# Giving each expert result half of its residual row, so that the end adds two parts in place of three

## The chip, the cores and the metric

One core of a Trainium2 chip runs the whole program. The metric is device microseconds of one execution, the median of several. The engines are TensorE (PE in the rows, with its weight loads as PEld), VectorE (DVE), ScalarE (ACT), GpSimd (POOL) and SyncE (SP, which only issues DMAs here).

## The reference

Two residual blocks over 8 graphs of 1024 tokens with 128 features, all in float32. The first normalises the rows, multiplies by the graph's adjacency matrix (plus epsilon on the diagonal) and runs two dense layers; the second is a mixture of 8 experts, of which each token takes the best 2.

```python
x = x + gnn(layernorm(x), adj)      # x1 from here on
#   agg = eps*xn + adj @ xn;  h = silu(rmsnorm(agg @ W1 + b1, w));  h @ W2 + b2
x = x + ffn(layernorm(x))
#   scores = xn2 @ Wg.T + bg;  the two best, softmax over the two
#   sum over the two e: p_e * (relu(xn2 @ W1[e].T + b1[e]) @ W2[e].T + b2[e])
```

## The kernel before, in words

The first part goes over sixteen groups of 512 tokens, two per graph, written out one after the other; `step(g, ...)` exists for each engine, and each engine works on several groups at once: adjacency product of group g, hidden layer of g-1, second layernorm and choice of experts for g-2, scatter of the rows of g-3. Products in float32 run as three passes over a high and a low part; ScalarE makes the high part (L745), VectorE the low one (`low_part`, L1077), TensorE multiplies (L499 to L501). VectorE also scales half of the hidden rows (`scale_hidden`, L1123), takes statistics, normalises the rows (`normed_rows`, L1115), and chooses the experts in small operations (`best`).

GpSimd does, in this order in each group: the layernorm-2 factors of g-2 (`ln2_factors`, L935 and L936), the rms factors of g-1 (same lines), the epsilon additions on the adjacency of g+1 (L949), in even groups `x_plus_b2` (L954) over the graph's rows, then eight indirect DMAs that scatter the rows of g-3 to the experts' places in DRAM (`scatter_rows`, L963, each followed by a small memset, L968), and in even groups the layernorm-1 factors for the next graph (L940 to L943). A row is written with three extra columns: where the result has to go, the gap of the two scores, and whether it is the first or the second choice. After group 15 the last scatters, factors and the table of tiles follow, each engine with its own written order.

The second part goes over 71 tiles of 256 rows, each of one expert, also written out, with a stage of its own for t, t-1 and t-2: SP loads the tile's rows (`slot`, L441) and its expert's weights (L449) up to four ahead; TensorE transposes the rows (L688), runs layer 1 in three passes and layer 2 (L709); ScalarE and VectorE make high and low parts (L870, L1305) and two relus each (L879, L1323); VectorE makes the share of the softmax (L1311 to L1316). For tile t-2 VectorE adds the bias to layer 2's result (`yb`, L1330), ScalarE multiplies it by the share (`ye`, L888), and GpSimd scatters the two halves to `parts` (L1034): the low-numbered expert's result of a token into the first half, the other's into the second. `ye` has four buffers, `yb` two.

At the end SP loads the first parts (L478) into eight free places as soon as these have landed, and then the second parts (L483). VectorE adds first (L1338) and second (L1340) parts to `x_all`, which has held x1 since the first part, chunk by chunk, and SP stores each chunk (L486).

`Order` is the kernel's way to let an engine wait for its own last instruction: `link(ins)` counts a semaphore up behind the instruction and waits for it.

Of the kernel before, what the change touches and what calls it, by code (L numbers as in the profile page):

```python
# [29 lines left out]
P = 128  # L30
# [3 lines left out]
def build(nc, x, adj, eps, W1, b1, rms_w, W2, b2, Wg, bg, F1, fb1, F2, fb2, out):  # L34
# [18 lines left out]
    ROW = D + 3  # L53
# [20 lines left out]
    with ctx:  # L74
# [64 lines left out]
        pause = sb("rest_of_pool", [P, P])  # L139

# [54 lines left out]
        ye, yb = block_of[0:4], block_of[4:6]  # L195
# [65 lines left out]
        s_row2 = sem("rows_second_ready")  # L261
        s_xT = sem("xn2_transposed")
# [37 lines left out]
        s_yb = sem("biased_result_ready")  # L300
# [15 lines left out]
        low_part_in = [chunk(siluT[:, 2 * i:2 * i + 2, :].rearrange("p c t -> p (c t)")) for i in range(2)]  # L316
        low_part_in += [chunk(r[:, :, :, :].rearrange("p c t d -> p (c t d)")[:, 0:CH * D]) for r in rows]
        low_part_in += [xn[:, :, :], chunk(aggT[:, :, :].rearrange("p s t -> p (s t)").bitcast(FP32))]
        low_part_in += [chunk(f[:, 3 * CH * D:4 * CH * D]) for f in flat]
        assert TPB == CH and len(low_part_in) == NCH  # L320
# [61 lines left out]
        def _(sp):  # L382
# [47 lines left out]
            def load_rows(t, k, first):  # L430
                wait(sp, s_eT, t - 3)
                wait(sp, s_goes, t - 3)
                wait(sp, s_share, t - 3)
                if t == 0:
# [9 lines left out]
            def load_weights(t, k, expert):  # L444
# [3 lines left out]
                wait(sp, s_yb, t - 3)  # L448
# [28 lines left out]
            for n in range(NCH):  # L477
                sp.dma_start(low_part_in[n], parts_t[:, 0, n * CH:(n + 1) * CH, :]).then_inc(s_low[n], 16)  # L478
# [15 lines left out]
        def _(pe):  # L494
# [188 lines left out]
            def tile(t, k):  # L683
# [17 lines left out]
                if live(t, 2):  # L701
# [3 lines left out]
                    wait(pe, s_yb, u - 1)  # L705
# [11 lines left out]
        def _(act):  # L717
# [148 lines left out]
            def tile(t, k):  # L866
# [23 lines left out]
            second_part(act, tile, 2)  # L890


        @block.gpsimd
        def _(pool):
            order = Order(pool, s_pool, 6)
# [84 lines left out]

            def step(g, par, b):
                order.step((g + 1) * 6)
                if has(g, 3):
                    pool.wait_ge(s_dest, g - 2)
                    pool.wait_ge(s_row2, g - 2)
                if has(g, 2):
                    ln2_factors(g - 2)
# [380 lines left out]
```

## Time and profile before

| | us |
|---|---|
| median of three runs (660.05, 666.8, 666.24) | 666.24 |
| the profiled execution's own time | 663.75 |
| its span, first to last instruction | 662.0 |

The span lies 1.75 us under the execution's own time. All rows below are of that one execution, with times in us from the start of its span. The TensorE clock that was granted has a mean of 0.961 of full speed.

### The profile page before, as it was taken

To read this page: it belongs to the slowest core of one execution; us is meant where nothing else is said; L and a number is where in the kernel's file an instruction comes from. 1 tells how busy PE (TensorE), PEld (TensorE's weight loads), DVE (VectorE), ACT (ScalarE), POOL (GpSimd) and SP (SyncE) were. 2 spreads that over 40 slices of the span, in tenths; PEclk is the share of its full clock that TensorE was granted. 3 is DMA by queue.
4 is the path that set the end of the run, shared out by engine and by line. 5 is a ranking of instruction groups with operands and counts; after the bars stand their busy time and mean duration, and the time that the engine had idled before them with its cause. 6 is when DMAs were issued, how large, how long until landed. Compare 5 with 4: busy or idle time off the path is not lost.

```text
span 662.0 us, 15342 instructions
## 1 busy us (share of the span) xinstructions
PE 583.9 (88%) x4389; PEld 537.2 (81%) x4389; DVE 478.3 (72%) x1598; ACT 366.1 (55%) x928; POOL 437.0 (66%) x739
## 2 busy tenths in 40 slices
PE   1789998999989999899997779999999999999910
PEld 0568887887878878788886779999999999999910
DVE  2546989889898898988875646666666666666647
ACT  4356586674866748667564435554555554555500
POOL 4232387878878788787886836677666677667640
PEclk9988999999999999999999769999999999999965
DMA  7991343244432444313550276667776667767699
GB/s 236 328 271 71 128 156 105 67 155 160 157 120 53 153 160 158 131 47 146 160 173 25 94 254 250 238 247 256 257 257 247 247 243 251 256 237 262 238 400 311
DMA packets 58490, 127.48 MB, mean 193 GB/s; under 512 B 8155, under 2 KB 31112, under 8 KB 58408
## 3 DMA queue, kind: packets, MB, share of 16 engines
q1 hardware_dynamic: 49048, 108.83, 47.7%
q0 software_dynamic: 8640, 17.00, 7.6%
q8 instruction: 37, 0.61, 0.4%
q10 hardware_dynamic: 720, 0.67, 0.3%
q14 instruction: 45, 0.37, 0.2%
HBM read 61.26 MB, written 24.10 MB: 129 GB/s over the span
## 4 chain that ended last, share of the span: by engine, by line
PE 59%; DVE 14%; ACT 8%; issue 8%; POOL 6%; DMA 3%; SPq 1%; POOLq 0%; DVEq 0%; ACTq 0%
PE ps_y L709 8%; PE ps_g L709 8%; PE ps_agg L499 6%; PE ps_t L506 5%; PE ps_agg L500 5%; PE ps_agg L501 5%; PE ps_y L559 5%; PE ps_h L499 4%; PE ps_h L501 4%; PE ps_h L500 4%; POOL slots L963 3%; DVE hn L1123 3%; ACT adjT_hi L745 3%; DVE adjT_lo L1077 2%; PE ps_t L688 2%
## 5 line engine op out<-in xcount | busy, mean ns | idle before, releaser
L1034 POOL DMA_INDIRECT parts<-adj_in,goes x142 | 138.5, 975 | 82.2 <-ACT adj_in L888 66.0
L963 POOL DMA_INDIRECT slots<-rows,dest x128 | 129.7, 1013 | 23.0 <-issue 23.0
L888 ACT ACTIVATE adj_in<-adj_in,share 128x128 f32<-128x128 f32 x142 | 49.4, 395 | 117.2 <-issue 109.9
L1077 DVE TENSOR_TENSOR adjT_lo<-ps_t,adjT_hi 128x512 fp32r<-128x512 f32 x128 | 88.1, 689 | 32.5 <-ACT adjT_hi L745 30.0
L745 ACT ACTIVATE adjT_hi<-ps_t 128x512 fp32r<-128x512 f32 x128 | 76.0, 595 | 61.2 <-PE ps_t L506 61.2
L506 PEld LDWEIGHTS ps_t<-ident,adj_in 128*128 128x128 f32 x512 | 65.4, 144 | 33.1 <-issue 13.8
L506 PE MATMUL ps_t<-ident,adj_in 128*128 128x128 f32 x512 | 78.7, 278 | 15.3 <-POOL adj_in L949 15.3
L499 PE MATMUL ps_agg<-adjT_hi,xn_split 128*128 128x512 f32 (+1 forms) x162 | 71.0, 438 | 8.1 <-DVE adjT_lo L1077 7.8
L1305 DVE TENSOR_TENSOR adjT_lo<-ps_t,adjT_hi 128x256 fp32r<-128x256 f32 x71 | 30.2, 425 | 64.4 <-ACT adjT_hi L870 64.4
L709 PE MATMUL ps_y<-W2e,hb 128*128 x576 | 70.2, 275 | 0.0
L709 PE MATMUL ps_g<-W2e,hn 128*128 x560 | 68.1, 275 | 0.0
L709 PEld LDWEIGHTS ps_y<-W2e,hb 128*128 128x128 f32 x576 | 67.5, 192 | 0.0
L709 PEld LDWEIGHTS ps_g<-W2e,hn 128*128 128x128 f32 x560 | 65.5, 192 | 0.0
L752 ACT ACTIVATE hn<-hb 128x512 f32<-128x512 f32 x64 | 39.8, 625 | 43.1 <-DVE hb L1088 43.1
L559 PE MATMUL ps_y<-W2s,siluT 128*128 128x128 f32 x512 | 61.9, 279 | 0.0
L500 PE MATMUL ps_agg<-adjT_lo,xn_split 128*128 128x512 f32 (+1 forms) x162 | 60.9, 376 | 0.0
L501 PE MATMUL ps_agg<-adjT_hi,xn_split 128*128 128x512 f32 (+1 forms) x162 | 60.8, 375 | 0.0
L559 PEld LDWEIGHTS ps_y<-W2s,siluT 128*128 128x128 f32 x512 | 59.4, 194 | 0.0
L499 PEld LDWEIGHTS ps_agg<-adjT_hi,xn_split 128*128 128x128 f32 x162 | 31.0, 191 | 16.4 <-DVE adjT_lo L1077 11.0
L1088 DVE TENSOR_TENSOR hb<-ps_h,b1s 128x512 f32<-128x512 f32 x62 | 40.4, 679 | 1.2 <-PE ps_h L501 1.1
L949 POOL TENSOR_TENSOR adj_in<-adj_in,eps_ident 128x128 f32<-128x128 f32 x64 | 29.1, 485 | 16.4 <-DMA adj_in<-in_adj 16.4
L501 PEld LDWEIGHTS ps_agg<-adjT_hi,xn_split 128*128 128x128 f32 x162 | 31.0, 191 | 5.8
(209 smaller groups left out, 1496.8 us busy)
## 6 DMA issues: line engine op xcount, KB each, us to landing
adj_in<-in_adj SPq DMA_DIRECT2D x16, 2048.0 KB
wcur<-expert_w SPq DMA_DIRECT2D x54, 578.0 KB, 3.6
xn_split<-expert_w SPq DMA_DIRECT2D x17, 578.0 KB
adj_in<-slots SPq DMA_DIRECT2D x71, 131.0 KB
expert_w<-parts SPq DMA_DIRECT2D x8, 512.0 KB, 7.3
out<-x_all SPq DMA_DIRECT2D x8, 512.0 KB, 5.8
parts<-adj_in,goes POOLq DMA_INDIRECT x142
slots<-rows,dest POOLq DMA_INDIRECT x128
```

Of the source, the lines that this page charges most:

```text
L499: pe.matmul(out_, w_hi, m_hi, start=start, stop=False)
L500: pe.matmul(out_, w_hi, m_lo, start=False, stop=False)
L501: return pe.matmul(out_, w_lo, m_hi, start=False, stop=stop)
L506: ins = pe.transpose(ps_t[m % 2][:, j * P:(j + 1) * P], adj_in[buf][:, j, m * P:(m + 1) * P], ident[:, :])
L559: ins = pe.matmul(ps_y[:, j * P:(j + 1) * P], siluT[:, c, j * P:(j + 1) * P], W2s[:, c, :], start=(c == 0 and j == 0), stop=(c == HC - 1 a ...
L709: ins = pe.matmul(ps_2[ku % 2][:, j * P:(j + 1) * P], hT[ku % 2][:, c, j * P:(j + 1) * P], of(W2e, expert)[:, c * D:(c + 1) * D], start=(c ...
L745: act.activation(adjT_hi[m % 2][:, :], ps_t[m % 2][:, :], ACT.Copy).then_inc(s_hi, 1)
L888: ins = act.activation(ye[ku][:, j, :], yb[ku % 2][:, j, :], ACT.Copy, scale=share[ku][:, j:j + 1])
L963: pool.indirect_dma_start(out=slots, out_offset=bass.IndirectOffsetOnAxis(ap=dest[q % 2][:, c, j:j + 1], axis=0), in_=rows[q % 2][:, c, j, ...
L1034: pool.indirect_dma_start(out=parts, out_offset=bass.IndirectOffsetOnAxis(ap=goes[u % 8][:, j:j + 1], axis=0), in_=ye[ku][:, j, :], in_off ...
L1077: dve.tensor_tensor(adjT_lo[m % 2][:, :], ps_t[m % 2][:, :], adjT_hi[m % 2][:, :].bitcast(FP32), ALU.subtract).then_inc(s_lo, 1)
L1088: dve.tensor_tensor(hb[:, j, :], banks[j % len(banks)][:, :], b1s[:, :], ALU.add).then_inc(s_hb, 1)
```

## The change

The columns of a row that is scattered become five: two new ones carry minus half of the row's mean and minus half of its standard deviation (variance plus epsilon, times its inverse root, times -0.5). GpSimd writes them with three small operations per group (`x1_columns`), for which it waits that the earlier scatters from the same buffer have landed; VectorE's next `ln2_aggregate` waits for them, and so does the scatter.

In a tile, ScalarE makes minus half of x1 from the loaded row and the two columns, into `ye`, a stage earlier than it scaled the result. VectorE then makes bias times share minus that (which is bias times share plus half of x1) and, once layer 2 is done, its result times the share plus that, straight out of PSUM. `yb` and ScalarE's scaling are gone. SP's loads, TensorE's layer 2 and the scatter wait for the new steps in place of the old ones. Since each of a token's two results now has half of x1, the first parts are loaded onto `x_all` itself, and one addition per chunk is left.

```diff
-    ROW = D + 3
+    HSTD, HMEAN = D + 3, D + 4
+    ROW = D + 5
...
             def load_rows(t, k, first):
+                wait(sp, s_hx, t - 3)
             def load_weights(t, k, expert):
-                wait(sp, s_yb, t - 3)
+                wait(sp, s_ye, t - 3)
             for n in range(NCH):
-                sp.dma_start(low_part_in[n], parts_t[:, 0, n * CH:(n + 1) * CH, :]).then_inc(s_low[n], 16)
+                sp.dma_start(x_all[:, n * CH:(n + 1) * CH, :], parts_t[:, 0, n * CH:(n + 1) * CH, :]).then_inc(s_low[n], 16)
...
 # TensorE, layer 2
-                    wait(pe, s_yb, u - 1)
+                    wait(pe, s_ye, u - 1)
...
 # ScalarE, tile
-                if live(t, 2):
-                    u, ku = t - 2, (k - 2) % 4
-                    act.wait_ge(s_share, u + 1)
-                    act.wait_ge(s_yb, u + 1)
-                    wait(act, s_ysc[ku], added(u // 4) if isinstance(u, int) else (u - ku) * (4 * J))
+                    wait(act, s_ysc[ku], added(u // 4))        # in the branch of tile t-1, behind the relus
                     for j in range(J):
-                        ins = act.activation(ye[ku][:, j, :], yb[ku % 2][:, j, :], ACT.Copy, scale=share[ku][:, j:j + 1])
-                    ins.then_inc(s_ye, 1)
+                        ins = act.activation(ye[ku][:, j, :], slot[ku][:, j, 0:D], ACT.Identity,
+                                             bias=slot[ku][:, j, HMEAN:HMEAN + 1], scale=slot[ku][:, j, HSTD:HSTD + 1])
+                    ins.then_inc(s_hx, 1)
...
 # GpSimd
+            def x1_columns(q):
+                wait(pool, s_scat[q % 2], (q // 2) * 128)
+                pool.wait_ge(s_rs2, q + 1)
+                order.link(pool.tensor_tensor(half_rstd2[:, :], rstd2[:, :], minus_half[:, 0:GT], ALU.mult))
+                pool.tensor_tensor(rows[q % 2][:, :, :, HMEAN], mv2[:, None, :, 0].broadcast_to([P, 2, GT]),
+                                   minus_half[:, None, 0:GT].broadcast_to([P, 2, GT]), ALU.mult)
+                pool.tensor_tensor(rows[q % 2][:, :, :, HSTD], ve2[:, None, :].broadcast_to([P, 2, GT]),
+                                   half_rstd2[:, None, :].broadcast_to([P, 2, GT]), ALU.mult).then_inc(s_rowx, 1)
...
                 if has(g, -1):
                     add_eps(g + 1, 1 - par, b + par)
+                if has(g, 2):
+                    x1_columns(g - 2)
...                                                    # x_plus_b2 and the scatters stand behind this
 # GpSimd, after group 15
             rms_factors(q)
             ln2_factors(q - 1)
             scatter_rows(q - 2, 1)
+            x1_columns(q - 1)
             ln2_factors(q)
+            x1_columns(q)
...
 # VectorE
             def ln2_aggregate(q):
+                wait(dve, s_rowx, q)
...
                 if live(t, 2):
                     u, ku = t - 2, (k - 2) % 4
+                    dve.wait_ge(s_hx, u + 1)
+                    for j in range(J):
+                        ins = dve.scalar_tensor_tensor(ye[ku][:, j, :], bcur[ku][:, CB2:CB2 + D], share[ku][:, j:j + 1],
+                                                       ye[ku][:, j, :], ALU.mult, ALU.subtract)
+                    shares.link(ins)
                     dve.wait_ge(s_l2, u + 1)
-                    wait(dve, s_ye, u - 1)
-                    dve.tensor_tensor(yb[ku % 2][:, :, :], ps_2[ku % 2][:, 0:TILE].rearrange("p (j d) -> p j d", d=D),
-                                      bcur[ku][:, None, CB2:CB2 + D].broadcast_to([P, J, D]), ALU.add).then_inc(s_yb, 1)
+                    for j in range(J):
+                        ins = dve.scalar_tensor_tensor(ye[ku][:, j, :], ps_2[ku % 2][:, j * P:(j + 1) * P],
+                                                       share[ku][:, j:j + 1], ye[ku][:, j, :], ALU.mult, ALU.add)
+                    ins.then_inc(s_ye, 1)
...
             for n in range(NCH):
                 dve.wait_ge(s_low[n], 16)
                 xv = x_all[:, n * CH:(n + 1) * CH, :]
-                shares.link(dve.tensor_tensor(xv, xv, low_part_in[n], ALU.add))
                 dve.wait_ge(s_high[n], 16)
                 dve.tensor_tensor(xv, xv, high_part_in[n], ALU.add).then_inc(s_sum, 1)
```

## Rows read from the trace of the kernel before

**Rows 1.** The page: busy us of each engine, share of the span, instructions.
```profile
PE 583.9 (88%) x4389; PEld 537.2 (81%) x4389; DVE 478.3 (72%) x1598; ACT 366.1 (55%) x928; POOL 437.0 (66%) x739
```

**Rows 2.** Windows: length, busy of PE, PEld, DVE, ACT, POOL, clock, DMA share, GB/s.
```profile
30.00:326.00 296.00, 278.27 (x1866) 239.70 (x1865) 251.19 (x773) 198.22 (x424) 209.04 (x336) 0.99 0.42 137
326.00:395.00 69.00, 55.02 (x393) 50.47 (x392) 42.02 (x161) 32.82 (x70) 46.09 (x76) 0.88 0.37 124
395.00:629.00 234.00, 234.00 (x2050) 233.95 (x2050) 154.43 (x613) 122.03 (x411) 162.48 (x272) 1.00 0.70 249
629.00:662.00 33.00, 2.92 (x27) 2.73 (x25) 19.73 (x18) 1.39 (x4) 7.17 (x12) 0.58 1.01 355
```

**Rows 3.** Timeline of a tile, VectorE: start, duration, work, [idle before, releaser].
```profile
604.49 0.42 DVE L1305 TENSOR_TENSOR adjT_lo<-ps_t,adjT_hi 128x256 fp32r<-128x256 f32 x1 [0.94 <-ACT adjT_hi L870]
...
606.43 0.42 DVE L1330 TENSOR_TENSOR adj_in<-ps_y,wcur 128x256 f32<-128x256 f32 x1 [0.19 <-PE ps_y L709]
...
607.93 0.42 DVE L1305 TENSOR_TENSOR adjT_lo<-ps_t,adjT_hi 128x256 fp32r<-128x256 f32 x1 [0.95 <-ACT adjT_hi L870]
```

**Rows 4.** Timeline of the tiles: ScalarE's scaling and GpSimd's scatters.
```profile
471.38 0.98 POOL L1034 DMA_INDIRECT parts<-adj_in,goes  x1 [0.61 <-issue]
...
606.93 0.69 ACT L888 ACTIVATE adj_in<-adj_in,share 128x128 f32<-128x128 f32 x2 [1.66 <-issue]
...
608.51 0.98 POOL L1034 DMA_INDIRECT parts<-adj_in,goes  x1 [0.90 <-ACT adj_in L888]
```

**Rows 5.** Timeline of the groups: VectorE and GpSimd at the same time.
```profile
231.22 2.37 POOL L954 TENSOR_TENSOR x_all<-x_all,b2s 128x1024 f32<-128x1024 f32 x1
231.31 2.56 DVE L1123 TENSOR_SCALAR hn<-hb,rms_rstd 128x512 f32<-128x512 f32 x1
...
251.76 0.46 POOL L949 TENSOR_TENSOR adj_in<-adj_in,eps_ident 128x128 f32<-128x128 f32 x1
...
252.18 0.64 POOL L949 TENSOR_TENSOR adj_in<-adj_in,eps_ident 128x128 f32<-128x128 f32 x1
...
303.71 0.69 DVE L1072 TENSOR_TENSOR xn_split<-xn,xn_split 128x512 fp32r<-128x512 f32 x1 [1.26 <-ACT xn_split L741]
303.84 1.41 POOL L963 DMA_INDIRECT slots<-rows,dest  x1 [0.16 <-issue]
...
349.32 0.88 DVE L1123 TENSOR_SCALAR hn<-hb,rms_rstd 128x512 f32<-128x512 f32 x2 [1.88 <-POOL rms_rstd L936]
```

**Rows 6.** Timeline and chain, an odd group after an even one.
```profile
247.11 0.20 POOL L935 TENSOR_TENSOR ve<-mv,ln_eps 128x4 f32<-128x4 f32 x1
247.39 1.01 POOL L936 TENSOR_TENSOR rstd<-ve,minus_half 128x4 f32<-128x4 f32 x1
...
248.95 1.11 DVE L1115 TENSOR_SCALAR rows<-x_all,mv,rstd 128x128 f32<-128x128 f32 x4
250.04 0.69 DVE L1077 TENSOR_TENSOR adjT_lo<-ps_t,adjT_hi 128x512 fp32r<-128x512 f32 x1
250.93 0.37 PE ps_agg L499
...
267.25 0.20 POOL L935 TENSOR_TENSOR ve<-mv,ln_eps 128x4 f32<-128x4 f32 x1 [2.87 <-DVE mv L1108]
```

**Rows 7.** Timeline of GpSimd after group 15.
```profile
347.96 0.20 POOL L935 TENSOR_TENSOR rms_var<-ss,rms_eps 128x4 f32<-128x4 f32 x1
...
360.69 0.19 POOL L935 TENSOR_TENSOR ve<-mv,ln_eps 128x4 f32<-128x4 f32 x1 [4.46 <-DVE mv L1108]
```

**Rows 8.** The end: windows (columns as in the second group) and the last addition.
```profile
637.00:648.00 11.00, 0.00 (x0) 0.00 (x0) 8.26 (x8) 0.00 (x0) 0.52 (x2) 0.50 1.02 385
648.00:656.00 8.00, 0.00 (x0) 0.00 (x0) 7.90 (x8) 0.00 (x0) 0.00 (x0) 0.50 1.14 345
656.00:661.00 5.00, 0.00 (x0) 0.00 (x0) 1.59 (x2) 0.00 (x0) 0.00 (x0) 0.50 0.97 284
...
656.40 1.23 DVE L1340 TENSOR_TENSOR x_all<-x_all,expert_w 128x1024 f32<-128x1024 f32 x1
```

More of the change, by code:

```diff
@@ L139, in build @@
         pause = sb("rest_of_pool", [P, P])
+        half_rstd2 = sb("half_rstd2", [P, GT])
         score = sb("score", [P, GT, E])
@@ L261, in build @@
         s_row2 = sem("rows_second_ready")
+        s_rowx = sem("rows_x1_columns_ready")
         s_xT = sem("xn2_transposed")
@@ L299, in build @@
         s_share = sem("share_ready")
-        s_yb = sem("biased_result_ready")
+        s_hx = sem("half_x1_ready")
         s_landed = sem("landed_counts_ready")
@@ L315, in build @@
         high_part_in = [chunk(expert_w_flat[:, i * CH * D:(i + 1) * CH * D]) for i in range(NCH)]
[L316 to L320, printed above, removed]
+        assert TPB == CH
         def wait(eng, s, v):
@@ L985, in step @@
                     pool.wait_ge(s_row2, g - 2)
+                    pool.wait_ge(s_rowx, g - 2)
                 if has(g, 2):
@@ L1007, in _ @@
             q = NG - 1
-            order.step((NG + 1) * 6)
+            order.step((NG + 1) * 7)
             pool.wait_ge(s_dest, q - 1)
             pool.wait_ge(s_row2, q - 1)
+            pool.wait_ge(s_rowx, q - 1)
             scatter_rows(q - 2, 0)
@@ L1014, in _ @@
             scatter_rows(q - 2, 1)
+            x1_columns(q - 1)
             ln2_factors(q)
+            x1_columns(q)
             pool.wait_ge(s_dest, q)
             pool.wait_ge(s_row2, q)
+            pool.wait_ge(s_rowx, q)
             for c in range(2):
@@ L1021, in _ @@
             pool.wait_ge(s_row2, q + 1)
+            pool.wait_ge(s_rowx, q + 1)
             for c in range(2):
@@ L1294, in _ @@
             ps_2 = [ps_y, ps_g]
-            shares = Order(dve, s_dve2, 2)
+            shares = Order(dve, s_dve2, 3)
             def tile(t, k):
+                shares.step(t * 3)
                 if live(t, 0):
@@ L1306, in tile @@
                                       xeT_hi[k % 2].bitcast(FP32), ALU.subtract).then_inc(s_eTc, 1)
-                    shares.step(t * 2)
                     dve.wait_ge(s_exp, t + 1)
@@ L1314, in tile @@
                     shares.link(dve.reciprocal(share_d[k][:, :], share_d[k][:, :]))
-                    wait(dve, s_ye, t - 3)
                     dve.scalar_tensor_tensor(share[k][:, :], share_n[k][:, :], 1.0, share_d[k][:, :],
@@ L1327, in tile @@
                     u, ku = t - 2, (k - 2) % 4
-                    dve.wait_ge(s_l2, u + 1)
-                    wait(dve, s_ye, u - 1)
-                    dve.tensor_tensor(yb[ku % 2][:, :, :], ps_2[ku % 2][:, 0:TILE].rearrange("p (j d) -> p j d", d=D),
-                                      bcur[ku][:, None, CB2:CB2 + D].broadcast_to([P, J, D]), ALU.add).then_inc(s_yb, 1)
+                    dve.wait_ge(s_hx, u + 1)
[3 more added lines that the diff above has]
+                    shares.link(ins)
+                    dve.wait_ge(s_l2, u + 1)
+                    for j in range(J):
+                        ins = dve.scalar_tensor_tensor(ye[ku][:, j, :], ps_2[ku % 2][:, j * P:(j + 1) * P],
+                                                       share[ku][:, j:j + 1], ye[ku][:, j, :], ALU.mult, ALU.add)
+                    ins.then_inc(s_ye, 1)
+                shares.end()
             second_part(dve, tile, 2)
@@ L1336, in _ @@
                 xv = x_all[:, n * CH:(n + 1) * CH, :]
-                shares.step((NTILE + n) * 2)
-                shares.link(dve.tensor_tensor(xv, xv, low_part_in[n], ALU.add))
                 dve.wait_ge(s_high[n], 16)
                 dve.tensor_tensor(xv, xv, high_part_in[n], ALU.add).then_inc(s_sum, 1)
-                shares.end()
 _INS = ["x", "adj", "L0_gnn_epsilon", "L0_gnn_W1", "L0_gnn_b1", "L0_gnn_rms_weight", "L0_gnn_W2", "L0_gnn_b2",
```

8 lines of the change are left out of this document (4 added, 4 removed).

## The prediction

> **What bounds the kernel now.** I read the page's busy shares first: TensorE is busy 88% of 662.0 us, but that is a mean over stages [rows 1]. So next the windows by stage [rows 2]. From 395 to 629 us (the expert tiles) TensorE is busy 234.00 of 234.00 us at full clock: nothing done elsewhere shows there unless another engine needs more than a tile's time. From 30 to 326 us (the sixteen groups) it is busy 278 of 296 us, so there are gaps for others to set. From 326 to 395 us it has 55 of 69 us, with GpSimd's scatters in the chain. From 629 us on it is all but idle, and the DMA share is 1.01. The change touches all four, so it is four sums.
>
> **1. The expert tiles: 0, bounds 0 and +2 us.** One VectorE round runs from 604.49 to 607.93, 3.44 us [rows 3]. The bias addition at 606.43 has 0.19 us of waiting ahead of it, so low part, share and relus end at 606.24 and take 1.75 us; the addition and the copy of the destinations end 0.95 us ahead of the next round, at 606.98, and take 0.55. So 2.3 of 3.44 us are filled; the rest is waiting, 0.19 for TensorE and 0.95 for ScalarE. Removed: the bias addition. Added: four scalar_tensor_tensor of 128x128. The trace has that operation only on few elements; the nearest row of the size is the row normalisation, 128x128 with two scalars per partition, four in 1.11 us [rows 6], so 0.26 us from start to start and 0.34 at the end of a chain. The bias addition has 0.42 for 256 elements [rows 3], which is the upper end. With 0.27 each, a drained pair in front of the wait for layer 2 (0.27 + 0.34) and a pair behind it (0.54) and the copy (0.55 less the addition's 0.34) make 1.75 + 0.61 + 0.54 + 0.21 = 3.11 us, 0.33 under the round; with 0.42 each it would be 3.6 us, over it. I take the first value, since its row has the same size. The first pair needs nothing of TensorE's current work, so it sits in the wait that now ends at 606.43. ScalarE's two activations per tile stay two; they move one stage ahead, and with 122 of 234 us busy [rows 2] it has room, also for their second operand per partition. Their new wait is for the scatter of the tile four back; it stands behind both relus, and who would pay is the next tile's transposed copy and so layer 1. The scatters of a tile start 2.1 us after its bias addition (606.43 and 608.51 [rows 3, 4]), the wait comes two and a half rounds later, some 8 us: covered. On SP, the row load waits for that activation and the weight load for the last addition; both are queued behind a wait for the old bias addition of the same time, so they move by 0.1 to 0.2 us inside a prefetch of two rounds. TensorE's own new wait is for a result two tiles old.
>
> The result reaches GpSimd earlier. Now it is 0.42 us on VectorE, then 0.69 on ScalarE, 606.43 to 607.62 [rows 3, 4]; then it will be 0.27 + 0.35 us on VectorE. That is 0.57 us earlier, and is used in part 4.
>
> **2. The groups: +3.0 us, bounds 0 and +6.7.** GpSimd gets three tiny operations per group, behind the epsilon additions and ahead of x_plus_b2 and the eight scatters. Each costs 0.20 us by the duration of such an operation and 0.28 by the distance to one that waits for it (247.11 to 247.39) [rows 6]; 0.6 to 0.84 us for three, I take 0.7. In odd groups that is paid by the 2.87 us for which GpSimd waits at 267.25 [rows 6]. In even ones it runs without a gap from its rms factors over x_plus_b2, the scatters and the layernorm-1 factors to the layernorm-2 factors of the next group, which end at 247.39 + 1.01 = 248.40. VectorE normalises the rows at 248.95, ends the next low part at 250.04 + 0.69 = 250.73, and the product that uses it starts at 250.93 [rows 6]. So the slack is 0.55 + 0.20 us less two handoffs; I take 0.6.
>
> There is a second effect. VectorE's scaling of the hidden rows, 0.88 us for two when alone, starts at 231.31 just behind x_plus_b2 (231.22, 2.37 us), and its first half takes 2.56 us: it stands until GpSimd is done. The other way round, an epsilon addition of 0.46 us (251.76) takes 0.64 (252.18) beside that scaling [rows 5]. With three tiny operations in front, x_plus_b2 starts some 0.7 us later, the scaling is issued ahead of it and ends about 1.7 us sooner. But GpSimd then waits for the scaling: 0.2 us for each of its halves by that row, 0.4; bounds 0 and 0.88. And x_plus_b2 then runs beside the choice of experts, whose small operations read two tensors in SBUF. The gain on VectorE can't pass the odd group's row normalisation, which waits for GpSimd. So a pair of groups becomes longer by 0.7 + 0.4 - 0.6 = 0.5 us, bounds 0 and 0.84 + 0.88 - 0.6 = 1.1. Six pairs have the layernorm-1 factors behind the change: 3.0 us.
>
> **3. The passage to the tiles: +0.7 us, bounds 0.5 and 1.3.** The rms factors of the last group start at 347.96, straight behind twelve scatters and with no wait [rows 7]; the three operations for group 13 now stand ahead of these: +0.7. Those of group 14 fall into GpSimd's wait of 4.46 us ahead of 360.69 [rows 7]. Those of group 15 stand ahead of the last sixteen scatters, but the first row load waits for SP's own register loads behind the table as well; 0, or 0.7 if the scatters are what it waits for.
>
> **4. The end: -1.5 us, bounds -2.5 and -0.6.** The change takes eight additions of 1.23 us off VectorE. The DMA windows tell what they are worth [rows 8]: 385 GB/s at a share of 1.02 while the second parts come in (637 to 648), 345 at 1.14 while the stores drain, 284 at 0.97 in the last 5 us. Eight loads and eight stores of 512 KB are 8.39 MB; at 385 and 345 GB/s they need 10.9 + 12.1 = 23.0 us whatever VectorE does, of the 24 there are from 637 to 661. The additions cost only where stores come too late to keep the rate: 5 us at 284 instead of 345, 0.9 us. The results that leave 0.57 us earlier start the loads of the first parts so much sooner: 0.6. Loading them onto x_all moves the same bytes.
>
> **Sum:** 0 + 3.0 + 0.7 - 1.5 = +2.2 us; 662.0 becomes 664.2. The profiled execution's own time is 663.75, so 666.0. The three runs lie from 660.05 to 666.8 with the median 2.5 us above the profiled one; I name 667, between 666.0 and 668.4.
>
> **The rivals.**
> *The scatters become the bound (slower).* In the loop GpSimd's unforced gap is 0.61 us, the usual one 0.90 [rows 4]: it has 0.29 us per tile to spare. VectorE's subtraction of two tensors in SBUF at 303.71 stretched a scatter that started under it from 0.98 to 1.41 us, +0.43 [rows 5]. The new first pair (weights' bias and half x1, both in SBUF) is such an operation, twice per tile. If one scatter per tile starts under it, 0.43 - 0.29 = 0.14 us over 71 tiles is +10 us: 677; if both do, +0.57 us, 40 us: 707. It decides from 0.29 us per tile. Against: the first pair ends near 609.4 by the sum of part 1, the second scatter starts about then, and a GpSimd that falls behind slides out from under it. The Trainium skill, "SBUF — State Buffer", section "Who interferes with whom", states that a VectorE instruction with two SBUF inputs contends with a GpSimd instruction that reads SBUF, and that whoever issues first holds the shared pair for its whole length. By that rule a scatter could lose up to the pair's whole 0.6 us, which is between the two prices. Chance 0.10.
> *VectorE becomes the bound (slower).* With 0.42 us for each new operation, 3.6 us a round: +0.16 x 71 = +11 us, 678. Chance 0.06.
> *The last additions were the bound (faster).* VectorE is busy for 7.90 of the 8 us from 648 to 656 [rows 8], and a store comes every two additions; seven of 1.23 us fewer (the first is done early) are -8.6 us: 657. Against it stands the DMA share over 1. Chance 0.07.
> *The freed scaling counts (faster).* If GpSimd's path in the even groups has more slack than I read, TensorE, which waits for the hidden rows, gains a half of the 1.7 us, since the choice of experts then stands beside x_plus_b2: some 0.8 us in each of six pairs, -4.8 + 0.7 - 1.5 = -5.6, 660. Chance 0.10.
>
> **How the numbers follow.** My forecast has 0.67. Its own bounds are -2.0 (0 + 0 + 0.5 - 2.5) and +9.4 (2 + 6.7 + 1.3 - 0.6), so 662 to 673 about the profiled time; with the runs' own spread of 3 us and the nearer rivals the range is 658 to 676. A change of 1% (6.6 us) is about what these runs can tell from none. Faster by more: the third rival and a part of the fourth, 0.11. Slower by more: the first two and the upper tail of the forecast, 0.21. The rest, 0.68, within 1%.
>
> **What would show it.** Loop: windows with TensorE at 1.00, a period of 3.43 us, VectorE filled for about 3.1 us a round. Groups: the scaling at about 0.9 to 1.3 us in even groups, x_plus_b2 later by some 1.1 us, the odd group's row normalisation ending its wait on GpSimd. Passage: rms factors of the last group still without a wait. End: eight additions with gaps for DMA, the last store as late as before less about 1.5 us. Wrong: a loop period over 3.43 us, a scatter that grows beyond 0.98, or a shorter pair of groups.

## The result, and the profile after

The changed kernel takes 668.35 us (median of 23 runs, 664.83 to 671.33), the kernel before 663.06 (23 runs beside them). One run of the kernel before, at 743.23, is no fast run and stands outside the ratio, which compares fast runs. The ratio is 1.0081, 95% interval 1.0061 to 1.01: 5.3 us slower, between 4.0 and 6.6, and so within the 1% that the forecast called no change. The profiled execution of the changed kernel has 666.09 us of its own and a span of 664.3. First the windows of its four stages (length, busy us of PE, PEld, DVE, ACT, POOL, clock, DMA share, GB/s), which answer to [rows 2].

```profile
30.00:326.00 296.00, 279.83 (x1867) 238.14 (x1865) 245.36 (x773) 198.48 (x425) 217.80 (x374) 0.99 0.41 137
326.00:395.00 69.00, 54.03 (x387) 49.66 (x386) 42.48 (x165) 34.28 (x72) 47.92 (x86) 0.88 0.38 125
395.00:629.00 234.00, 233.23 (x2039) 232.49 (x2038) 190.67 (x816) 141.44 (x408) 161.87 (x271) 1.00 0.70 246
629.00:662.00 33.00, 5.04 (x45) 4.85 (x43) 13.64 (x20) 1.72 (x4) 7.94 (x14) 0.64 1.05 373
```

VectorE has 36 us more to do in the tiles and 6 less at the end, and neither shows much. To see where the time went, the span is cut at events that both kernels have: the scaling of the hidden rows of groups 1, 13 and 15, the first row transposes of tiles 0, 4 and 70, and the end. The starts come from the timelines, the table holds their differences in us (from the one profiled execution of each kernel; the last rows are experiments, told of below).

| kernel | group 1 to 13 | 13 to 15 | 15 to tile 0 | tile 0 to 4 | 4 to 70 | 70 to end |
|---|---|---|---|---|---|---|
| before | 245.73 | 36.71 | 34.44 | 13.31 | 226.25 | 38.68 |
| changed | 247.45 | 38.19 | 33.68 | 13.75 | 227.58 | 38.83 |
| columns alone | 247.42 | 38.20 | 33.90 | 14.33 | 226.46 | 38.40 |
| no columns | 246.61 | 36.78 | 31.59 | 12.97 | 226.85 | 38.76 |
| rows ahead | 247.54 | 38.25 | 34.22 | 16.06 | 225.83 | 38.66 |
| end alone | 245.70 | 36.75 | 34.41 | 13.71 | 226.61 | 38.90 |
| longer keep-busy | 247.44 | 38.21 | 33.12 | 13.34 | 227.15 | 38.69 |
| long pieces | 247.55 | 38.24 | 32.83 | 14.69 | 227.36 | 36.17 |

The first two columns repeat to some tenth: the groups cost 1.7 + 1.5 = 3.2 us wherever the new columns are written, and nothing where they are not, but for one pair of groups of the run without columns. The tiles from 4 to 70 take 226.1 to 226.6 with the old tile and 226.8 to 227.6 with the new one, 0.8 to 0.9 more in the mean (226.1 is the kernel before with a move, run 7 below; the run with its rows loaded ahead, 225.83, is left out). The end is the same, 38.4 to 38.9, in all rows of the table but one. The stretch from group 15 to tile 0 scatters by 3 us and the start before group 1 (62.7 to 67.6 in all traces) by 5, both in kernels with and without the change, so a single pair of profiles can't say anything of them. In this pair they favour the changed kernel, by 2.06 us (its group 1 scaled at 64.82 against 66.88) and 0.76. Without these two the spans would differ by 5.1 us and not by 2.3, near the 5.3 of the medians.

**In the groups** the chain of waits of the changed kernel now runs through GpSimd (start, duration, work; an even group and the beginning of the odd one behind it):

```profile
188.34 0.16 POOL half_rstd L980
188.58 0.12 POOL rows L981
...
188.87 0.40 POOL rows L983
189.27 2.37 POOL x_all L950
...
201.46 0.98 POOL slots L959
...
202.90 1.68 POOL rstd L937
...
205.51 1.01 POOL rstd L932
206.62 1.13 DVE rows L1129 x4
```

The three new operations stand in it with 0.93 us (188.34 to 189.27). The waits of the same stretch (100 to 310 us; total, times, longest) have a kind that the kernel before had not:

```profile
DVE rows L1129 <- POOL rstd L932: 6.5, 5, 1.3
...
PE ps_y L530 <- DVE rows L1129: 5.1, 5, 1.0
```

In each odd group VectorE waits 1.3 us for GpSimd before it normalises the rows, and TensorE 1.0 us for these. In return the scaling of the hidden rows, which began under x_plus_b2 and took up to 2.56 us for its first half [rows 5], is issued ahead of it and takes 0.88 for both:

```profile
188.36 0.88 DVE L1137 TENSOR_SCALAR hn<-hb,rms_rstd 128x512 f32<-128x512 f32 x2
```

**In the tiles** VectorE's round is this (timeline; in brackets the idle time ahead and its releaser):

```profile
605.77 0.42 DVE L1320 TENSOR_TENSOR adjT_lo<-ps_t,adjT_hi 128x256 fp32r<-128x256 f32 x1
...
607.45 0.60 DVE L1343 SCALAR_TENSOR_TENSOR adj_in<-wcur,share,adj_in 128x128 f32<-128x128 f32 x2
608.64 0.61 DVE L1348 SCALAR_TENSOR_TENSOR adj_in<-ps_y,share,adj_in 128x128 f32<-128x128 f32 x2 [0.59 <-PE ps_y L709]
...
609.23 0.42 DVE L1320 TENSOR_TENSOR adjT_lo<-ps_t,adjT_hi 128x256 fp32r<-128x256 f32 x1
```

A pair of the new operations takes 0.60 us, and 0.59 us of the 3.46 are still spent waiting for TensorE: VectorE has room. The tiles' 142 scatters keep their mean (0.975 us before, 0.976 now). They keep it because of when they start: the first new pair, which reads two tensors in SBUF, begins when a tile's first scatter is nearly over and ends about when the second starts (0.01 us of overlap in the median). The one scatter that started with 0.26 us of the pair still to run took 1.12 us (timelines of VectorE and GpSimd):

```profile
593.61 0.60 DVE L1343 SCALAR_TENSOR_TENSOR adj_in<-wcur,share,adj_in 128x128 f32<-128x128 f32 x2
...
593.95 1.12 POOL L1047 DMA_INDIRECT parts<-adj_in,goes  x1 [0.17 <-issue]
```

The 68 scatters that were already under way when the pair began took 0.977 us at most. What costs the loop is another thing. This is the chain of waits at the slowest tile of the loop, 4.03 us where 3.43 is usual (SPq is SyncE's queue of DMA issues and register loads):

```profile
525.25 0.35 DVE adj_in L1348
525.80 1.19 SPq L449
527.03 0.27 SPq L426
...
527.59 0.79 SPq L427
...
528.93 3.18 DMA adj_in<-slots
532.16 0.44 PE ps_t L688 x2
```

SP waits for the new last addition (L1348), issues the weights of one tile (L449), loads the two registers of the next (L426, L427), issues its rows at 528.93, and TensorE needs these 0.46 us before it gets them, at 531.70 (timeline):

```profile
532.16 0.44 PE L688 MATMUL ps_t<-ident,adj_in 128*128 128x128 f32 x2 [0.46 <-DMA adj_in<-slots]
```

The row loads leave 3.31 us ahead of their transposes in the median (3.53 before), and some land after the need. Behind tile 5 TensorE waits for rows twice, 0.46 us here and 0.31 us fourteen tiles later, and not once in the kernel before. Seven tiles there took more than 3.48 us, against one before; the old tile can be late too, though, with one tile of 3.91 us in the run of the columns alone.

**At the end** only eight additions are left, and they are over at 652.77 (timeline), more than 11 us before the end. The windows say what runs on (length, busy PE, PEld, DVE, ACT, POOL, clock, DMA share, GB/s):

```profile
643.82 8.95 DVE L1358 TENSOR_TENSOR x_all<-x_all,expert_w 128x1024 f32<-128x1024 f32 x7
```
```profile
641.00:648.00 7.00, 0.00 (x0) 0.00 (x0) 5.27 (x5) 0.00 (x0) 0.00 (x0) 0.50 1.02 405
648.00:653.00 5.00, 0.00 (x0) 0.00 (x0) 4.53 (x4) 0.00 (x0) 0.00 (x0) 0.50 1.08 363
653.00:658.00 5.00, 0.00 (x0) 0.00 (x0) 0.00 (x0) 0.00 (x0) 0.00 (x0) 0.50 1.14 344
658.00:663.00 5.00, 0.00 (x0) 0.00 (x0) 0.00 (x0) 0.00 (x0) 0.00 (x0) 0.50 0.99 290
```

The rates are those of [rows 8] again, with the same fall in the last 5 us, although nothing is late on VectorE any more. The second parts are loaded once the last scatter that they need has landed, which the two chains show, first of the kernel before and then of the changed one:

```profile
630.40 5.07 DMA parts<-adj_in,goes
635.49 0.34 SPq L483
```
```profile
632.00 5.86 DMA parts<-adj_in,goes
637.88 0.34 SPq L483
```

### The profile page after: what moved, and what is told of

Its sections match the earlier page's. It is cut to its first block, busy times and chain, and to the rows that moved or that the text cites. A ratio compares the mean times of both kernels' runs of the same rounds, so it can differ in the third digit from the quotient of the medians.

```text
span 664.3 us, 15539 instructions
## 1 busy us (share of the span) xinstructions
PE 585.3 (88%) x4389; PEld 535.4 (81%) x4389; DVE 502.9 (76%) x1803; ACT 387.5 (58%) x928; POOL 447.7 (67%) x787
## 4 chain that ended last, share of the span: by engine, by line
PE 54%; POOL 20%; DVE 7%; ACT 5%; issue 5%; DMA 5%; SPq 2%; POOLq 0%; DVEq 0%
POOL slots L959 9%; PE ps_y L709 9%; PE ps_g L709 9%; PE ps_agg L499 5%; PE ps_agg L500 4%; PE ps_agg L501 4%; PE ps_h L499 4%; PE ps_h L501 4%; PE ps_h L500 4%; PE ps_y L559 3%; PE ps_t L506 3%; PE ps_t L688 2%; POOL rest_of_pool L964 2%; POOL x_all L950 2%; DVE adjT_lo L1090 2%
## 5 line engine op out<-in xcount | busy, mean ns | idle before, releaser
L870 ACT ACTIVATE adjT_hi<-ps_t 128x256 fp32r<-128x256 f32 x71 | 27.3, 384 | 89.3 <-PE ps_t L688 89.3
L883 ACT ACTIVATE adj_in<-adj_in 128x128 f32<-128x128 f32 x142 | 61.6, 482 | 0.0
L499 PEld LDWEIGHTS ps_agg<-adjT_hi,xn_split 128*128 128x128 f32 x162 | 31.0, 191 | 21.1 <-DVE adjT_lo L1090 16.2
L1348 DVE SCALAR_TENSOR_TENSOR adj_in<-ps_y,share,adj_in 128x128 f32<-128x128 f32 x72 | 21.9, 346 | 20.5 <-PE ps_y L709 20.5
```

Source lines behind the costliest of these rows:

```text
L499: pe.matmul(out_, w_hi, m_hi, start=start, stop=False)
L883: ins = act.activation(ye[ku][:, j, :], slot[ku][:, j, 0:D], ACT.Identity, bias=slot[ku][:, j, HMEAN:HMEAN + 1], scale=slot[ku][:, j, HSTD ...
```

## The experiments

Theory A, from the two traces: the columns cost the groups 3 us through GpSimd's path, the later row loads cost the loop 1 to 2 us, and the end gains nothing because transfers set it. In runs 1 and 2 theory B puts the whole loss on the loop and the end, theory C on the columns. Where a ratio stands, it is against the kernel before, run beside; its medians there are 662.8 to 664.6.

**1. The columns alone.** The kernel before with the wider rows and `x1_columns`, which nothing reads.

```diff
+    HSTD, HMEAN = D + 3, D + 4
+    ROW = D + 5
...
+                if has(g, 2):
+                    x1_columns(g - 2)
```

> The kernel before, with the two new columns written by GpSimd's three small operations per group and scattered, but not used: loop and end are as before. Theory A (the columns lengthen GpSimd's path in the even groups, by 0.5 us in a pair of groups, and push the last group's rms factors by 0.7 us; the rest of the change's +5.3 us lies in the loop): +2 to +4 us against the kernel before, about 666. Theory B (the whole loss comes from the loop and the end; what the groups show is chance): 0, 663. Theory C (the columns are the whole loss): +5, 668.

665.05 us, ratio 1.0033 (1.0004 to 1.0063), +2.2 us. By the table the groups cost 3.2 us and the loop nothing, which lies in the upper part of that interval. `x_plus_b2` shows the pair of groups, 41.62 us from one to the next as in the changed kernel (41.11 before):

```profile
189.58 2.38 POOL L957 TENSOR_TENSOR x_all<-x_all,b2s 128x1024 f32<-128x1024 f32 x1
...
231.20 2.38 POOL L957 TENSOR_TENSOR x_all<-x_all,b2s 128x1024 f32<-128x1024 f32 x1
```

So the groups' cost belongs to the columns, and it is not the whole loss.

**2. No columns.** The changed kernel with the three operations taken out (see its expectation for what the output leaves out).

```diff
             def x1_columns(q):
-                wait(pool, s_scat[q % 2], (q // 2) * 128)
-                pool.wait_ge(s_rs2, q + 1)
...
+                pool.sem_inc(s_rowx, 1)
```

> The changed kernel with the three small operations left out; the two columns are constants set once (so half of x1 in the results is replaced by other values, and the output leaves x1 out). Theory A: the groups are as before, and what is left is the later row loads of the loop, +1.5 to +3 us: about 665. Theory B: +5, 668. Theory C: 0 or a little below, 663.

662.45 us, ratio 0.9999 (0.9972 to 1.0026). The loss is gone, more than theory A had it: by the number of the time this is the value of theory C. The table tells the parts apart. The loop keeps its cost (226.85), and the stretch from group 15 to tile 0 is 31.59 us, shorter by 1.2 to 2.9 than in the other rows of the table, which a single profile can't assign. From `x_plus_b2` of group 4 on, pairs of groups take 40.94 to 41.27 us (41.10 to 41.27 before); the pair ahead of that took 42.51. Runs 1 and 2 add up to +1.9 us, each with some 2 us to either side; the 5.3 of the whole change lies at or beyond the edge of that, so whether its parts cost more together than alone stays open.

**3. Rows ahead of weights.** SP issues the rows of tile t+1 before the weights of tile t.

```diff
-                    first, expert = of_table(t)
-                    load_rows(t, k, first)
-                    load_weights(t, k, expert)
+                    expert = of[0][1]
+                    if t + 1 < NTILE:
+                        of[0] = of_table(t + 1)
+                        load_rows(t + 1, (k + 1) % 4, of[0][0])
+                    load_weights(t, k, expert)
```

> The changed kernel with SP loading the rows of tile t+1 ahead of the weights of tile t, where it loaded them behind: a row load no longer stands behind the wait for the result of four tiles back. In the profile a row load leaves only 3.3 us ahead of its transposes (3.5 in the kernel before), and lands some 2.5 us later. Theory A (late row loads cost the loop about 1.8 us and no more): lead of the row loads over 5 us, no tile period over 3.45, first to last transposes back to 239.6; the time is 2 us under the changed kernel, about 666. Theory C (the row loads cost nothing, the stalls seen were chance): 668. Theory B: the whole +5 goes, 663.

665.68 us, ratio 1.0037 (1.0013 to 1.0061). The lead of a row load, from its issue to its transposes, is now two rounds, 6.8 us here (timelines of SP and TensorE: the load of 502.55 is for the transposes of 509.37):

```profile
502.55 0.34 SPq L441 DMA_DIRECT2D adj_in<-slots  x1
...
509.37 0.38 PE L693 MATMUL ps_t<-ident,adj_in 128*128 128x128 f32 x2
```

From tile 3 on no tile takes more than 3.44 us, and tiles 4 to 70 take 225.83: 1.75 us under the changed kernel and 0.4 under the one before. Runs 8 and 10 below, with the rows ahead too, have 226.0 and 225.8. So the loop's loss is the late row loads. The profile gives it back in the first tiles (16.06 against 13.75), nearly all of it between the transposes of tile 2 and those of tile 3: 6.97 us with a mean granted clock of 0.56, against 4.68 with 0.71 in the changed kernel, and TensorE paused 1.02 us between the two. The reason is not shown. SP's wait for the last scatters, ahead of the rows of tile 4, is only 0.2 us; the weights of tile 1, now behind the rows of tile 2, leave 2.67 us behind tile 0's transposes, where they left after 0.18, and no run tests whether that is it. The profiled execution (669.52) was the slowest of this kernel's twelve, so it doesn't account for their median, which is 2.7 us under the changed kernel's.

**4. x_plus_b2 in the odd groups**, where GpSimd had 2.87 us of waiting [rows 6].

```diff
-                if par == 0 and has(g, 0):
+                if par == 1 and has(g, 0):
                     pool.wait_ge(s_xn, b * 2 + 2)
```

> The changed kernel with x_plus_b2 moved from the even to the odd groups, where GpSimd has 2.9 us of waiting (some 2.2 with the new columns). Theory A (GpSimd's unbroken path through the even groups is what the new columns lengthen): the pair of groups gets shorter than 41.62 us, by 0.5 to 1.5 us, and the time falls by 3 to 9 us below the changed kernel, to 659 to 665. Rival (the odd group pays what the even one gains, or another engine sets the pair): a pair of 41.3 to 42, and 667 to 671.

657.3 us, ratio 0.9905 (0.987 to 0.9939): some 11 us under the changed kernel, more than expected. A pair takes 39.64 us (163.88 to 203.52, shown under run 7), 2 us less. So GpSimd's unbroken path through the even groups had set the pair.

**5. The end alone.** The kernel before, with one addition per chunk as in the changed one.

```diff
-                sp.dma_start(low_part_in[n], parts_t[:, 0, ...
+                sp.dma_start(x_all[:, n * CH:(n + 1) * CH, :], parts_t[:, 0, ...
...
-                shares.link(dve.tensor_tensor(xv, xv, low_part_in[n], ALU.add))
```

> The kernel before with nothing changed but its end: the first parts are loaded onto x_all and one addition per chunk is left (here the output leaves x1 out, since the rows and the loop carry none of it). Theory A (the DMA transfers set the end, the additions lie beside them): 0 against the kernel before, within 1 us, and the last 5 us still run at 285 to 300 GB/s with the additions long over. Rival (the prediction's part 4: the stores come too late to keep the rate): -0.9 us. Rival (the last additions were the bound): -8.6 us.

664.26 against 664.6 us, ratio 0.9991 (0.9964 to 1.0017). The end takes 38.90 us (38.68 before) and the last window shows the same fall:

```profile
658.00:663.00 5.00, 0.00 (x0) 0.00 (x0) 0.00 (x0) 0.00 (x0) 0.00 (x0) 0.50 0.91 266
```

Eight additions of 1.23 us less gave no gain there. The rival of 8.6 us is excluded; the 0.9 of the prediction is inside the interval of the time, but not in the trace.

**6. Longer keep-busy.** Behind the last group TensorE bridges the wait for the hidden rows with transposes of no use.

```diff
-            keep_busy(ps_g, 30)
+            keep_busy(ps_g, 42)
```

> The changed kernel with 42 in place of 30 of the transposes that only keep TensorE at work while it waits for the last group's hidden rows. In the traces with the new columns TensorE stands still for 2.3 to 2.8 us there (1.3 to 1.8 without them) and its granted clock is 0.50 for the 3.4 us behind it (1.00 without them). Theory A (the columns' 0.7 us in front of the last rms factors costs a further 1.04 us through the clock): clock 1.00, the scatters of group 14 end 25.4 us after the last scaling (26.45 in the changed kernel, 24.23 before), the time 1 us lower, about 667. Rival (the clock falls anyway, or nothing behind it is on the path): the same time as the changed kernel, 668.

667.27 us, ratio 1.0054 (1.0031 to 1.0076). Behind the wait, first of the changed kernel, then of this one, stand the first transposes of hidden rows, with TensorE's pause in brackets, and a window (the clock is the third number from the end, 0.50 being the lower of its two levels, 1.2 GHz):

```profile
351.94 1.09 PE L523 MATMUL ps_y<-ident,hn 128*128 128x128 f32 x4 [2.81 <-ACT hn L757]
...
351.96:353.46 1.50, 1.50 (x7) 1.50 (x8) 1.12 (x4) 0.34 (x1) 1.29 (x3) 0.50 0.00 0
```
```profile
352.48 0.63 PE L523 MATMUL ps_y<-ident,hn 128*128 128x128 f32 x4 [1.16 <-ACT hn L757]
...
352.50:354.00 1.50, 1.29 (x10) 1.08 (x11) 1.12 (x4) 0.79 (x2) 1.29 (x3) 1.00 0.00 0
```

In the changed kernel TensorE paused 2.81 us there, and the clock fell; here it paused 1.16, and it did not. The last scatter of group 14 starts 25.45 us behind the start of the last scaling, as theory A said (26.45 in the changed kernel). The time is in its direction, with intervals that overlap, so that this reaches the end is not shown. The kernel before stands close by: its profile has a pause of 1.79 us and the full clock (24.23), and run 5, which is the same up to there, has one of 1.97 and the clock at 0.50 (25.55). So the columns' 0.7 us make this loss usual, but they are not its only cause.

**7. The same move in the kernel before** (the diff of run 4).

> The kernel before, with x_plus_b2 moved to the odd groups as in the run that moved it in the changed kernel (657.3 there, pairs of 39.65 us). Theory A (with that move GpSimd no longer sets the groups, and the new columns cost a pair nothing): a pair of 39.6 here too, 653 to 654.5; the difference of the two is what the passage and the loop cost, 3 to 4 us. Rival (the columns cost a pair their 0.5 us or more wherever x_plus_b2 stands): a pair of 39.1 or less, 650 to 652, a difference of 5 to 7.

651.87 us, ratio 0.9819 (0.9784 to 0.9854). The rival was right: the pair is 39.17 us here, so the columns cost 0.5 us in a pair again, with x_plus_b2 gone from the even groups' path. The two timelines show which (x_plus_b2, and a comparison of the choice of experts); first run 4, then this one:

```profile
163.88 2.39 POOL L950 TENSOR_TENSOR x_all<-x_all,b2s 128x1024 f32<-128x1024 f32 x1
203.52 2.38 POOL L950 TENSOR_TENSOR x_all<-x_all,b2s 128x1024 f32<-128x1024 f32 x1
...
164.77 1.54 DVE L1106 TENSOR_TENSOR tied<-score,top 128x32 f32<-128x32 f32 x1
168.06 0.19 DVE L1106 TENSOR_TENSOR tied<-rest,top 128x32 f32<-128x32 f32 x1
```
```profile
162.16 2.57 POOL L954 TENSOR_TENSOR x_all<-x_all,b2s 128x1024 f32<-128x1024 f32 x1
201.33 2.57 POOL L954 TENSOR_TENSOR x_all<-x_all,b2s 128x1024 f32<-128x1024 f32 x1
...
163.79 0.99 DVE L1093 TENSOR_TENSOR tied<-score,top 128x32 f32<-128x32 f32 x1
```

A comparison that takes 0.19 us alone, and reads two tensors in SBUF, lasts until `x_plus_b2` is done: 1.54 us where the columns stand ahead of `x_plus_b2`, 0.99 where they don't. The Trainium skill, "SBUF — State Buffer", section "Who interferes with whom", says of such a VectorE instruction that it contends with a GpSimd instruction that reads SBUF; these rows agree.

**9. x_plus_b2 ahead of the columns,** in the odd groups.

```diff
-                if has(g, 2):
-                    x1_columns(g - 2)
...
-                if par == 0 and has(g, 0):
+                if par == 1 and has(g, 0):
...
                     x_plus_b2(b)
+                if has(g, 2):
+                    x1_columns(g - 2)
```

> The changed kernel with x_plus_b2 in the odd groups, as in the run that gave 657.3, but with the new columns behind x_plus_b2 instead of ahead of it. There a pair of groups took 39.65 us, against 39.15 in the kernel before with the same move; in the changed one x_plus_b2 starts 1.7 us later and a comparison of VectorE's choice of experts, 0.19 us alone, lasts 1.54 beside it (0.99 in the kernel before). Theory A (the 0.5 us are this stretch and lie on the way through VectorE and TensorE): the comparison at 1.0 or less, a pair of 39.2, the time 3.5 us lower, about 654. Rival (the columns cost GpSimd's path their 0.5 us wherever they stand): a pair of 39.6, 657.

654.13 us, ratio 0.9852 (0.9815 to 0.9889). The comparison takes 0.95 us, the pair 39.27:

```profile
162.21 2.58 POOL L950 TENSOR_TENSOR x_all<-x_all,b2s 128x1024 f32<-128x1024 f32 x1
201.48 2.59 POOL L950 TENSOR_TENSOR x_all<-x_all,b2s 128x1024 f32<-128x1024 f32 x1
...
163.89 0.95 DVE L1106 TENSOR_TENSOR tied<-score,top 128x32 f32<-128x32 f32 x1
```

So in that order the columns cost a pair 0.1 us, where they cost 0.5 before, and the comparison's stretch was the way by which they cost it.

**8, 10 and 11. The moves together.** Beside the move of `x_plus_b2` these have the row loads ahead from tile 9 on, and behind the last group, in run 10:

```diff
-            scatter_rows(q - 2, 0)
+            scatter_rows(q - 2, 0, (0, 1))
             rms_factors(q)
             ln2_factors(q - 1)
+            scatter_rows(q - 2, 0, (2, 3))
...
             ln2_factors(q)
-            x1_columns(q)
...
                 scatter_rows(q - 1, c)
+            x1_columns(q)
```

Run 8 has the two later scatters between the two factors, and `x_plus_b2` behind the columns; run 11 is the kernel before with the same moves, so it has no columns.

> The changed kernel with four moves: x_plus_b2 in the odd groups, the row load of a tile ahead of the weights of the tile before it (from tile 9 on), the last group's rms factors two scatters earlier on GpSimd, and the last group's new columns behind the scatters of group 14. Theory A: 657.3 with the first alone, less 1.5 us of loop, less 2.7 + 1.0 us from the earlier rms factors (TensorE's pause falls under 2 us, so its clock stays at 1.00) and less 1.1 us for the columns: 650 to 652, under both kernels. Rival (the passage is bound by other work, such as the weights or SP's loads, so the last two moves bring nothing): 655 to 656.

> The changed kernel with five moves: x_plus_b2 in the odd groups and ahead of the new columns; the row loads ahead of the weights; the last rms factors and with them the layernorm-2 factors of group 14 two scatters earlier; the last columns behind the scatters of group 14. In the version that gave 655.8 only the rms factors stood earlier, and the layernorm-2 factors behind the two scatters took most of it back: rows of group 14 normalised 4.4 us after the last scaling, 1.46 otherwise. Theory A (what is late there is this path): 2.5 us less from it, and up to 3.5 from the pairs: 650 to 653. Rival (the first row load waits for other work): 655.

> The kernel before with the same moves, as far as they apply to it: x_plus_b2 in the odd groups, row loads ahead, the last rms and layernorm-2 factors two scatters earlier. It shows whether the change is worth anything once GpSimd's order is mended. Theory A (the end gains nothing, and the columns cost what they cost): 649 to 650, 1 to 4 us under the changed kernel with the moves. Rival (with its costs hidden the change shows a gain): 2 us or more above that kernel.

Run 8: 655.8 us, ratio 0.9879 (0.9849 to 0.9909), the rival's value. The stretch from group 13 to 15 fell from 39.40 (run 4) to 36.66 as meant, but that from 15 to tile 0 grew from 33.06 to 37.96: the layernorm-2 factors of group 14 had come behind two scatters. Nor did TensorE's pause fall under 2 us: it was 3.17, with the clock at 0.50 behind it (in run 10 it was 1.91, and the clock fell too). Run 10: 649.12, ratio 0.9776 (0.9744 to 0.9807), some 19 us under the changed kernel. Run 11: 647.81, ratio 0.9748 (0.9715 to 0.9782), the fastest of all. Both beat the two kernels of this case. Between them the change costs 1.3 us, which is inside the intervals, so it shows no gain even where most of its costs are hidden.

**12. Long pieces.** The changed kernel with stores in pieces of 4 KB, where they were 512 bytes; the output's rows stand in another order.

```diff
-        out_t = out.rearrange("(t p) d -> p t d", p=P)
+        out_t = out.rearrange("(p t) d -> p t d", p=P)
```

> The changed kernel with its stores in pieces of 4 KB, as the loads of the two parts have them, where they were pieces of 512 bytes (here the output's rows stand in another order, so that a partition's rows of a chunk lie together). It asks what sets the end once the additions do not: they are over 11 us ahead of the end of the changed kernel's trace, the loads run at 385 to 420 GB/s and the stores at 345, then at 285 to 300 for the last 5 us. Theory A (the transfers set the end, and the short pieces their rate): the stores at 385 or more, the time from the last tile's transposes to the end down from 38.8 us by 1.5 to 3 us, the time 666. Rival (something else sets the end, such as SP's issuing or the additions): 38.8 us and 668.3 as in the changed kernel.

665.32 us, ratio 1.0028 (1.0001 to 1.0055), some 3 us under the changed kernel's. The end takes 36.17 us, 2.66 less:

```profile
653.00:658.00 5.00, 0.00 (x0) 0.00 (x0) 1.27 (x2) 0.00 (x0) 0.00 (x0) 0.50 1.02 419
658.00:663.00 5.00, 0.00 (x0) 0.00 (x0) 0.00 (x0) 0.00 (x0) 0.00 (x0) 0.50 0.86 351
```

The stores now run at 419 GB/s where they ran at 344, so the size of their pieces sets the end, and the additions do not (the last window is full for only 4.3 of its 5 us, a share of 0.86). SP's issuing changed with the pieces: in the changed kernel a store's issue lasts up to 3.80 us and the last one starts 4.93 us behind the last addition, here each lasts 0.33 us. That it was the transfers which held up SP is argued from the DMA share of 0.99 or more in all windows of the changed kernel's end; no run tells the two apart.

## Why the prediction was right or wrong

It named 667 us and a change that runs could hardly tell from none; they gave 668.35 and a loss of 5.3 us (4.0 to 6.6), which is clear of zero. That 667 lies so near is in part luck: it was counted from 663.75 and raised for the three runs at hand, while the kernel before came to 663.06, and from there the sum of +2.2 leads to 665.3. Two of the four terms were wrong.

- **Tiles, 0: the operations right, a wait missed.** A pair of new operations was put at 0.61 us and takes 0.60; the second pair, at 0.54, takes 0.61. VectorE is filled for 2.9 us of a round, against 3.11. The rival of VectorE as the bound is out. So is that of the scatters, by what was said against it: the pair ends about when the second scatter starts. Its price is real, 0.15 us where 0.26 us of the pair were left (0.43 for 0.56 left in [rows 5]), but only one scatter of 142 paid more than 0.03 us of it. The step that failed is SP's: "by 0.1 to 0.2 us inside a prefetch of two rounds". The delay is 0.2 us as stated, but the prefetch is one round, 3.53 us from the issue of a row load to its transposes, and where TensorE waited in the changed kernel the rows came 3.2 and 3.5 us after their issue. The price is 0.8 us (table), inside the bounds of 0 to 2, and run 3 took it away.
- **Groups, +3.0, and passage, +0.7: the mechanism right, the size close.** The table has 3.2 us for both. Of six pairs of groups four grew by 0.46 to 0.52 us, where 0.5 was predicted, and the last by 0.33. In the first, whose even group has no scatters on GpSimd, it became 0.8 shorter (41.08 to 40.30): that is the fourth rival, freed scaling, in the one place where GpSimd has slack. The terms behind the 0.5 were each a little off: `x_plus_b2` starts 0.97 us later behind the rms factors (4.02 us against 3.05), where the sum had 0.7 + 0.4, so the slack must have been some 0.5 and not 0.6. Each part was seen as told: the scaling at 0.88 us, the odd group's row normalisation waiting for GpSimd, the rms factors of group 15 later by 0.69 (behind group 14's x_plus_b2). Not foreseen was what this 0.69 does to TensorE's clock (run 6), 1.04 us on the way to the scatters of group 14, and that the three operations of group 15 put 1.06 more in front of these. Neither is seen in the first row load. SP issues it 6.75 us (before) and 7.41 us (changed) behind the step of VectorE for which SP waits there (`tail`, L1282 in the changed kernel), and that step is not later in the changed kernel: 22.9 us behind the start of the last scaling, against 23.4.
- **End, -1.5: wrong.** It measured 0.15 the other way. Of its two parts, the 0.9 rested on the reading that the last 5 us ran at 284 GB/s because stores came late. They run at 266 to 290 without the additions (run 5 and the changed kernel), so late stores were not the reason. The 0.6 rested on results that leave 0.57 us earlier and so start the loads of the first parts sooner. They do leave earlier: the last scatter that SP waits for starts 6.53 us after the last tile's transposes, before 7.08 (two more tiles are scattered behind it, for which SP does not wait). But the step after that failed. It is the second parts' loads that wait for this scatter, and it now needs 5.86 us to land (before 5.07), so they start 0.24 us later and not 0.6 sooner. SP issues the first parts' loads 1.66 us after these transposes (before 1.32), of which it waits 0.5 us for landings (before 1.6), so it is held up mostly by its own work; that the scatter is slower because these loads now stand nearer to it is argued, not shown. The rival in which the last additions were the bound is excluded by run 5.

The misses at the end and in the loop pushed the same way, which is most of why the +5.3 lies above the forecast's sum of +2.2, inside its bounds of -2.0 and +9.4. What the traces show, 3.2 in the groups, 0.8 in the loop and 0.15 at the end, adds up to 4.2 us; the other 1.1 is placed nowhere, and lies inside the interval of the time.

## What to carry to other kernels

A few tiny operations cost what their engine's path costs: ask in which order that engine works, and whether anything in the loop waits for its last step; here 0.9 us on GpSimd became 0.5 us in each pair of groups, and moving one larger operation gave back 2 us of each. Here the last stage had a DMA share of about 1 throughout, and eight additions taken off VectorE there gained nothing, while longer pieces did: look at the size of the pieces first. Read the lead of a load from its issue to its use, not from the number of buffers.

## What the runs showed of the hardware that had not been expected

- Stores in pieces of 512 bytes ran at 344 GB/s and fell to 266 to 290 in their last 5 us; in pieces of 4 KB they ran at 419 to the end. The Trainium skill, "DMA: Bandwidth & Descriptors", section "Specifications", puts the size from which the line rate is had at 512 bytes; on these rows it is not had there, and the measurement decides. Its section "Why small descriptors are slow (HBM only)" has a fixed cost of about 3 cycles per packet beside one for each 32 bytes, which makes 16 for 512 bytes. The estimate worked out from it, 419 x 16/19 = 353 GB/s, is near the 344; the fall at the end stays unexplained.
- TensorE's clock fell at a place where little had changed: it stayed at 1.00 after the pause of 1.79 us (before), and was at 0.50 after those of 1.97 (run 5) and 2.81 (changed). Four transposes of hidden rows then took 1.09 us (changed) where they had taken 0.63.
- A VectorE operation of 0.19 us stood for up to 1.54 beside one of GpSimd that had started before it. The other way round, a scatter that started while a VectorE pair with two inputs in SBUF had 0.26 us left took 1.12 us, but those already under way when the pair started took 0.977 at most, three of them with the whole pair beside them.
